# Batch 0 tile by tile through two adapters, another order of loads and weight halves, and swapped halves of the mix product

## What was changed

Batch 0 takes its tiles one by one through D, U, D, U (`FRONT`); the second adapter of batch 0 has its own weights, vectors and bias rows (`ws1`, `vec1`, `ubs1`) and its own place for the transposed tiles. The first Laplacian's additions move from POOL to DVE and stand in the slots. x is loaded first; the 4 rows of coefficients, then three quarters of W1 and one of W2, go through ACT's queue at once. The vectors g1 and be1 are loaded as rows and transposed on TensorE, and no longer in columns of single elements. Of the 16 chunks of W2, DVE subtracts the mean from 8 (with the scaling by g1 in the same instruction), POOL from 8; high and low halves of W2 are made four chunks at a time. In the mix product the half that multiplies the older state comes first, and only the second half waits for the transpose of the new one; the last mix product but one has its later steps one slot later.

```diff
+FRONT = (
+    dict(l=-8, t0=-7, d0=-6, u0=-5, t1=-4, d1=-3, u1=-2, t2=-1),
+    dict(l=-7, t0=-5, d0=-4, u0=-3, t1=-2, d1=-1, u1=0, t2=1),
+    dict(l=-5, t0=-3, d0=-2, u0=-1, t1=0, d1=1, u1=2, t2=3),
+    dict(l=-3, t0=-1, d0=0, u0=1, t1=2, d1=3, u1=4, t2=5),
+)
+def place_first():
+    for j, f in enumerate(FRONT):
+        SLOT[f["l"] - 1].append(("LP", 0, j))
+        SLOT[f["l"]].append(("L0", 0, j))
+        SLOT[f["t0"]].extend([("T", 0, 0, j), ("XG", 0, 0, j)])
+        SLOT[f["t1"]].append(("T", 1, 0, j))
+        SLOT[f["t1"] + 1].append(("XG", 1, 0, j))
+        SLOT[f["t2"]].append(("T", 2, 0, j))
+        SLOT[f["u0"]].append(("U", 0, 0, j))
+        SLOT[f["u1"]].append(("U", 1, 0, j))
+    for j, f in enumerate(FRONT):
+        SLOT[f["d0"]].append(("D", 0, 0, j))
+        SLOT[f["d1"]].append(("D", 1, 0, j))
...
-    at(11, ("MA", n))
-    at(12, ("MN", n))
-    at(13, ("MB", n))
-    at(15, ("ST", n))
+    c = int(n == NTILE - 2)
+    at(11 + c, ("MA", n))
+    at(12 + c, ("MN", n))
+    at(13 + c, ("MB", n))
+    at(15 + c, ("ST", n))
...
-    -22: [("W1", 0)], -20: [("W1", 1), ("W2L", 1)], -18: [("W1", 2), ("W2L", 2)], -16: [("W1", 3), ("W2L", 3)],
-    -12: [("CS", c) for c in range(4)], -11: [("CS", c) for c in range(4, 8)],
-    -10: [("CS", c) for c in range(8, 12)], -9: [("CS", c) for c in range(12, 16)],
-    -7: [("CA",), ("CB",), ("CM",)],
-    -6: [("CE", c) for c in range(4)], -5: [("CE", c) for c in range(4, 8)],
-    -4: [("CE", c) for c in range(8, 12)], -3: [("CE", c) for c in range(12, 16)],
-    -1: [("LO", c) for c in range(4)], 0: [("LO", c) for c in range(4, 8)],
-    1: [("LO", c) for c in range(8, 12)], 2: [("LO", c) for c in range(12, 16)] + [("SI",)],
+    -8: [("CW", 0), ("W2L", 1)], -7: [("W1", 0), ("UA", 0), ("W2L", 2)],
+    -6: [("UB", 0), ("W1", 1), ("LR", 1), ("W1L", 3), ("W2L", 3), ("BG",)],
+    -5: [("CW", 1), ("LU", 1)] + [("CS", c) for c in range(4)],
+    -4: [("UA", 1), ("W1", 2), ("B1",)] + [("CS", c) for c in range(4, 9)],
+    -3: [("UB", 1), ("LV", 1), ("LR", 2)] + [("CS", c) for c in range(9, 14)],
+    -2: [("W1", 3), ("CA",)],
+    -1: [("CM",)] + [("CG", c) for c in range(8, 12)] + [("CE", c) for c in range(4)] + [("CP", c) for c in range(8, 12)] + [("LH", 0)],
+    0: [("LO", 0)] + [("CG", c) for c in range(12, 16)] + [("CE", c) for c in range(4, 8)] + [("CP", c) for c in range(12, 16)] + [("LH", 1)],
+    1: [("LO", 1), ("LH", 2)], 2: [("LO", 2), ("LH", 3), ("SI",)], 3: [("LO", 3)],
...
+            load_x(0)
             for n, t in enumerate((id1, id2)):
                 sp.dma_start(ids[:, n], spread(t)).then_inc(s_ids, 16)
-            for n, t in enumerate((zx, zy, zr, alpha)):
-                sp.dma_start(cin[:, n], spread(t).to_broadcast([P, L])).then_inc(s_cin, 16)
-            load_x(0)
-            for dst, t in ((bg1[:, :, 0], be1), (bg1[:, :, 1], g1)):
-                sp.dma_start(dst, t.rearrange("(c p) -> p c", p=P)).then_inc(s_small, 16)
+            for n, t in enumerate((be1, g1)):
+                sp.dma_start(brow[16 * n:16 * n + 16], t.rearrange("(c p) -> c p", p=P)).then_inc(s_brow, 16)
...
-            act.wait_ge(s_small, 6 * 16)
-            act.wait_ge(s_coef, 7)
             for g in sorted(SLOT):
...
+                if e[0] == "CE":
+                    w = w2_raw[e[1]]
+                    dve.wait_ge(s_cs, 3)
+                    stt(w, w, bg1[:, e[1], 1:2], mean, ALU.mult, ALU.subtract, s_cen)
...
+            def first_lap(r):
+                a, c = lh[:, r % 2], xin[:, r + 1]
+                if r == 0:
+                    dve.wait_ge(xin_ld, 112)
+                dve.tensor_tensor(x1[:, r], xin[:, r], xin[:, r + 2], ALU.add).then_inc(l0v, 1)
...
-                    wait_turn(pe, 4, l, j)
...
-                    for h in range(2):
+                    for h in (1, 0):
+                        if h == 0:
+                            wait_turn(pe, 4, l, j)
```

More of the change, by code:

```diff
@@ L26 @@
 TAIL = 16
-SLOT = {g: [] for g in range(-24, NQ + TAIL)}
+SLOT = {g: [] for g in range(-9, NQ + TAIL)}
 def is_mix(n):
     return n // NT % EVERY == EVERY - 1
-FIRST = {0: (-5, -3, -1, 1), 1: (1, 2, 3, 4), 2: (-3, -2, 0, 1)}
+FIRST = {1: (1, 2, 3, 4), 2: (-3, -2, 0, 1)}
 def place_front(m):
@@ L48, in place_front @@
     at = lambda c, *events: SLOT[b + c].extend(events)
-    if m > 0:
-        at(0, ("LV", 2 * m))
+    at(2 * (m == 1), ("LV", 2 * m))
+    at(0, ("LU", 2 * m))
     at(1, ("CW", 2 * m))
     at(2, ("UA", 2 * m))
-    at(3, ("UB", 2 * m), ("D", 0, m), ("XG", 0, m, 0), ("LR", 2 * m + 1))
+    at(3, ("UB", 2 * m), ("D", 0, m, None), ("XG", 0, m, 0), ("LR", 2 * m + 1))
     for j in range(NT):
@@ L98, in place_mix @@
     at(10, ("MX", n))
-    at(11, ("MA", n))
-    at(12, ("MN", n))
-    at(13, ("MB", n))
-    at(15, ("ST", n))
-for _m in range(L):
+    c = int(n == NTILE - 2)
[3 more added lines that the diff above has]
+    at(15 + c, ("ST", n))
+for _c, _events in {-2: [("CS", 14), ("CS", 15)], -1: [("CB",)]}.items():
+    SLOT[_c].extend(_events)
+place_first()
+for _m in range(1, L):
     place_front(_m)
@@ L135, with down_of, ups_of, ups_before @@
 TURN = {e[1:]: i for i, e in enumerate(find("T"))}
-BANK = {e: i % 3 for i, e in enumerate(find(("D", "U")))}
+DOWN = {e[1:]: i for i, e in enumerate(find("D"))}
+UP = {e[1:]: i for i, e in enumerate(find("U"))}
+SHIFT = {e[1:]: i for i, e in enumerate(find(("XG",)))}
 BANK_USE = find(("D", "U"))
+BANK = {e: i % 3 for i, e in enumerate(BANK_USE)}
+def down_of(y, m, j):
+    return DOWN[y, m, j if m == 0 else None] + 1
+def ups_of(w):
+    return max(UP[w % 2, w // 2, j] for j in range(NT)) + 1
+def ups_before(w):
+    return 0 if w < 2 else ups_of(0 if w == 2 else w - 1)
 def build(nc, x, zx, zy, zr, id1, id2, alpha, dn_w1, dn_b1, up_w1, up_b1, ln_g1, ln_b1,
@@ L188, in build @@
         ones = sb("ones", [P, 2, P], F16)
-        ident = sb("ident", [2, 2])[:, :]
+        ident = sb("ident", [32, 32])[:, :]
+        brow = sb("brow", [32, P])
         cin = sb("cin", [P, 4, L])
@@ L194, in build @@
         tiny = sb("tiny", [P, 96])
-        dnb, eps, epsw = (tiny[:, n:n + 1] for n in range(3))
+        eps, epsw = tiny[:, 1:2], tiny[:, 2:3]
+        dnb = tiny[:, 58:60]
         wsm, sgn = tiny[0:4, 3:4], tiny[0:4, 56:57]
@@ L208, in build @@
         s_cin = sem("s_cin")
-        s_small = sem("s_small")
+        s_rows = sem("s_rows")
+        s_brow, s_bgt, s_bg1 = sem("s_brow"), sem("s_bgt"), sem("s_bg1")
         s_ids = sem("s_ids")
@@ L273, in spread, with tile_cols @@
             return t.rearrange("(a n) -> a n", a=1)
+        def tile_cols(j):
+            return slice(0, D) if j is None else slice(j * P, (j + 1) * P)
         def nth_out(n):
@@ L286, in build @@
         w1_raw = [xr[:, 1].rearrange("p a b -> p (a b)"), x3t.rearrange("p a b c -> p (a b c)").bitcast(F32),
-                  late[:, 16:20].rearrange("p a b -> p (a b)"), late[:, 10:14].rearrange("p a b -> p (a b)")]
+                  late[:, 16:20].rearrange("p a b -> p (a b)"), xr[:, 1].rearrange("p a b -> p (a b)")]
         wt_area = wts.rearrange("p a b c -> p (a b c)").bitcast(F32).rearrange("p (c d) -> p c d", d=D)
@@ L290, in build @@
         w2_raw = [w2_place[c // NT][:, c % NT] for c in range(FC)]
-        b1_raw = ft[0:2].rearrange("p a b c -> p (a b c)").bitcast(F32)
+        b1_raw = late[0:2, 12:16].rearrange("p a b -> p (a b)")
+        ws1 = late[:, 10:12].rearrange("p a b -> p (a b)").bitcast(F16).rearrange("p (u w d) -> p u w d", u=2, w=2)
+        vec1 = late[:, 12:14]
+        ubs1 = late[:, 1].bitcast(F16)[:, 0:D]
+        ws_of = lambda w: ws1 if w == 1 else ws
+        vec_of = lambda w: vec1 if w == 1 else vec
+        ubs_of = lambda w: ubs1 if w == 1 else ubs
+        ft_of = lambda t, m: ctp if (t, m) == (0, 1) else ft
         bt_raw = late[0:2, 10]
@@ L324, in load_vec, with load_up @@
                 i = pick(w)
-                wait(sp, xn_done, w * NT)
+                if w == 1:
+                    sp.wait_ge(s_b1, 1)
+                wait(sp, xn_done, ups_before(w))
                 for n, t in enumerate((ln_g[w % 2], ln_b[w % 2])):
-                    sp.dma_start(vec[:, n], t[bass.ds(i, 1)].to_broadcast([P, D])).then_inc(vec_ld, 16)
+                    sp.dma_start(vec_of(w)[:, n], t[bass.ds(i, 1)].to_broadcast([P, D])).then_inc(vec_ld, 16)
+            def load_up(w):
+                i = pick(w)
                 wait(sp, ubl_done, w)
+                if w >= 2:
+                    sp.wait_ge(relu_done, down_of(w % 2, w // 2 - 1, NT - 1))
                 for n, t in enumerate((up_b[w % 2], ln_b[w % 2])):
-                    sp.dma_start(ubr[2 * n:2 * n + 2], t[bass.ds(i, 1)].to_broadcast([2, D])).then_inc(vec_ld, 16)
-                sp.dma_start(dnb, dn_b[w % 2][bass.ds(i, 1)].rearrange("a p -> p a")).then_inc(vec_ld, 16)
+                    sp.dma_start(ubr[2 * n:2 * n + 2], t[bass.ds(i, 1)].to_broadcast([2, D])).then_inc(ubr_ld, 16)
```

(138 more changed lines are left out.)

71 lines of the change are left out of this document (32 added, 39 removed).

## The program it belongs to

```python
x = x + laplacian_terms(x, zX, zY, zR)                       # per batch
x = x + LN(h + relu(h @ Wd[id] + bd[id]) @ Wu[id] + bu[id])  # adapter 1, weights by id of the batch
x = x + LN(h + relu(h @ W1[id] + b1[id]) @ W2[id] + b2[id])  # adapter 2
# stage 4, batches in sequence
h   = LN(gelu(z @ W1 + b1), g1, be1)        # 512 -> 2048
phi = LN(h @ W2 + b2, g2, be2)              # 2048 -> 512
for l in range(16):
    s = (1 - a) * s + a * phi[l]
    if (l + 1) % 4 == 0:                    # mix
        s = LN(gelu(concat(s, s_list[-2]) @ Wt + bt), gt, bet)
    s_list.append(s)
x = x + stack(s_list)
```

## Where the time went without the edit

| | |
|---|---|
| time, median of 3 runs | 1895.91 us (1894.17 to 1899.45) |
| time of the profiled execution | 1893.15 us |
| its span | 1891.3 us |
| PE busy | 1717.2 us (91%) |
| DVE busy | 1357.8 us (72%) |
| POOL busy | 854.9 us (45%) |
| ACT busy | 793.7 us (42%) |
| up block, 12 matmuls of 128x512 at full clock | 2.59 us |

### One profiled run, no edit

One profiled execution on the slowest core, in us unless ns is written; L12 is line 12 of the kernel. 1 busy time (PEld: TensorE's weight loads), 2 busy tenths in 40 slices (PEclk: granted clock), 3 DMA queues, 4 the chain that ended last, 5 costly groups with the idle time before them and its releaser, 6 DMA issues.

```text
span 1891.3 us, 25252 instructions
## 1 busy us (share of the span) xinstructions
PE 1717.2 (91%) x7732; PEld 756.0 (40%) x7732; DVE 1357.8 (72%) x2026; ACT 793.7 (42%) x1787; POOL 854.9 (45%) x1083
## 2 busy tenths in 40 slices
PE   0637979999999999999999999999999999999996
PEld 0113334444444444444444444444444444444442
DVE  6566777868676786868677686868678686867433
ACT  3154434444444444444444444444444344444331
POOL 4193444545444454535445453545444454543112
PEclk9868989999999999999999999999999999999998
DMA  8406555465646456565545446566555556555321
GB/s 246 122 18 145 112 121 125 103 132 115 142 93 140 87 105 133 107 148 118 134 97 121 100 100 139 110 148 115 131 99 103 113 106 142 118 107 101 79 55 47
DMA packets 568051, 216.21 MB, mean 114 GB/s; under 512 B 520424, under 2 KB 536808, under 8 KB 565226
## 3 DMA queue, kind: packets, MB, share of 16 engines
q1 hardware_dynamic: 565228, 206.21, 51.6%
q10 hardware_dynamic: 2688, 8.39, 1.2%
HBM read 71.91 MB, written 16.78 MB: 47 GB/s over the span
## 4 chain that ended last, share of the span: by engine, by line
PE 42%; DVE 23%; POOL 12%; issue 11%; DMA 6%; SPq 3%; ACT 3%; DVEq 0%; POOLq 0%; ACTq 0%
PE hp L920 16%; PE phi L934 15%; POOL tiny L429 5%; DMA late<-late 4%; DVE late L682 4%; PE fp L985 4%; DVE tiny L717 3%; DVE y L682 3%; DVE hl L682 3%; PE fp L901 3%; DVE xr L682 3%; POOL lh L429 2%; PE fp L968 2%; POOL x L429 2%; POOL la L429 2%
## 5 line engine op out<-in xcount | busy, mean ns | idle before, releaser
L920 PE MATMUL hp<-w1s,x3t 128*128 128x512 f16 x3072 | 713.6, 382 | 55.1 <-DVE late L682 46.2
L934 PE MATMUL phi<-w2s,late 128*128 128x512 f16 x3072 | 712.9, 382 | 39.5 <-DMA late<-late 39.3
L429 POOL TENSOR_TENSOR tiny<-tiny 128x1 f32<-128x1 f32 x544 | 271.4, 499 | 885.0 <-DVE tiny L686 625.4
L920 PEld LDWEIGHTS hp<-w1s,x3t 128*128 128x128 f16 x3072 | 300.2, 99 | 432.2 <-DVE late L682 57.4
L934 PEld LDWEIGHTS phi<-w2s,late 128*128 128x128 f16 x3072 | 299.1, 98 | 416.7 <-DMA late<-late 58.8
L561 ACT ACTIVATE hp<-hp 128x512 f32<-128x512 f32 x256 | 148.9, 582 | 438.4 <-PE hp L922 437.4
L682 DVE SCALAR_TENSOR_TENSOR late<-hp,late 128x512 f16<-128x512 f32 x256 | 174.4, 681 | 74.0 <-ACT late L567 74.0
L682 DVE SCALAR_TENSOR_TENSOR xr<-y,tiny,xr 128x512 f32<-128x512 f32 x128 | 173.5, 1356 | 74.2 <-POOL tiny L429 74.2
L553 ACT ACTIVATE hl<-xr 128x512 f16<-128x512 f32 x128 | 80.5, 629 | 345.0 <-DVE xr L682 345.0
L553 ACT ACTIVATE late<-hp 128x512 f16<-128x512 f32 x256 | 152.8, 597 | 49.7 <-DMA late<-late 42.2
L567 ACT ACTIVATE late<-hp 128x512 f16<-128x512 f32 x256 | 151.6, 592 | 0.0
(11 more groups left out here) (104 smaller groups left out, 1716.5 us busy)
## 6 DMA issues: line engine op xcount, KB each, us to landing
xin<-in_x SPq DMA_DIRECT2D x16, 1024.0 KB
out<-xr SPq DMA_DIRECT2D x48, 256.0 KB, 2.9
wraw<-in_L_cond_W SPq DMA_DIRECT2D x32, 256.0 KB, 3.0
xin<-in_x SPq DMA_DIRECT2D x32, 252.0 KB
wraw<-in_L_cond_down_w SPq DMA_DIRECT2D x16, 256.0 KB, 2.8
wraw<-in_L_cond_up_w SPq DMA_DIRECT2D x16, 256.0 KB, 3.3
vec<-in_L_cond_ln_g SPq DMA_DIRECT2D x16, 256.0 KB
late<-in_L_cond_W ACTq DMA_DIRECT2D x4, 1024.0 KB, 15.1
```

Source lines behind the costliest of these rows:

```text
L429: pool.tensor_tensor(out_, a, b, op).then_inc(done, 1)
L920: pe.matmul(h, x3t[:, u, k, j * P:(j + 1) * P], w1s[:, v, k, cols], start=(k == 0 and u == 0 and v == 0), stop=False)
L934: last = pe.matmul(phi[:, n % 2], ht[:, q % 4, u, k], w2s[:, v, NT * fc + k], start=(fc == 0 and k == 0 and t == 0), stop=(fc == FB - 1 an ...
```

## Forecast, written ahead of the run

The prediction took TensorE to bound the middle, so only start and end could move: 1895.9 us less 42 us at the start (54 us less 12 us given back) and 6 us at the end gave 1848 us, between 1830 and 1872.

## Measured

Faster: a run takes 1.0% less time than it did.

The new kernel takes 1876.53 us (median of 4 runs, 1874.01 to 1877.53), the kernel before, run beside it, 1895.04 us. The ratio is 0.9896, with a 95% interval of 0.9877 to 0.9916: 18.5 us or 1.0% faster. That is less than half of the 48 us forecast, and above the range.

What follows compares the result with a forecast made beforehand.

Steps and rivals of the forecast that it cites:

- The first up block starts near 92 us, 54 us earlier: Start: the first up block, taken to stand at 145.7 us, moves to near 92 us through three estimated savings.
- Tile 0 through both adapters without the other three: 10 us: Start, ahead of the first up block: tile 0 passes both adapters without waiting for the other three tiles, 10 us saved.
- Entering the slots without waiting for the late vectors: 15 us: Start: ScalarE enters the slots without the late vectors, until then awaited to 36.9 us; estimated 15 us saved.
- GpSimd's run halved and put behind the first roots: 29 us: Start: GpSimd's mean subtractions from W2, 98.23 to 127.51 us, are halved and follow the first tile's roots; 29 us saved.
- 12 us given back between up blocks 0 and 5: Between up blocks 0 and 5: later tile passes, subtractions and halves of W2 cost 12 us, leaving 42 us gained.
- VectorE becomes the chain itself: Start: VectorE's added work, some 10 us, lengthens the start by 10 us, to about 1906 us; chance of slower 0.03.
- At the end 6 us: End: half the last 24 matmuls run ahead of the last state's transpose, whose copy skips the previous gelu; 6 us saved.
- In the middle nothing: Middle, 300 to 1860 us: TensorE is busy 1522 of 1560 us and hardly waits for the transpose; no gain.

## Review

### Why the prediction was wrong

**The main cause of what was measured.** The kernel is 18.5 us faster (1895.04 to 1876.53 us) because TensorE reaches the sixth of the 256 up blocks 19.6 us earlier; behind it 6.1 us are lost in the middle and 5.8 us won at the end, by one trace of each. Of these 19.6 us, the shared folding of W2 brings 6.1 us by itself (with it alone the kernel before took 1884.82 us), and together with the new order of loads and ScalarE's earlier entry 9.2 us (1881.50 us). Batch 0 tile by tile, with the first Laplacian inside the slots and another order of W1's quarters, brings the other 10.4 us, by the difference of the traces; these three were not separated. Two traces of kernels with the same start put this block 0.3 us apart; the rest of the kernel scatters by more, so whole times need not show the same shares. More doesn't come because VectorE now sets the pace from the first up block to the sixth: it is busy 57.81 of 67.10 us there, in the kernel before 46.74 of 62.30 us. Taking 6.5 us of its work out brought that block 6.1 us earlier (1867.11 us in all).

**"The first up block starts near 92 us, 54 us earlier": the step that failed.** The 92 us were nearly right, 87.81 us measured. The 145.7 us from which they were counted were not the first up block but the third. The first two blocks stood at 112.24 and 116.89 us; behind them TensorE waited 25.86 us for VectorE, and only then came the block at 145.7 us. So the first block came 24.4 us earlier and not 54 us: 33.5 us of the 54 us had never been ahead of it. Two of the three causes named for the 54 us don't touch that block either. With the new loads and entry alone it started 1.0 us earlier, with the new folding alone 3.1 us later, with both at 111.94 us, 0.3 us earlier. Block by block the story is 24.4 us, 31.1 us for the third, 19.6 us for the sixth.

**"Tile 0 through both adapters without the other three: 10 us": too small for the first block, near for the sixth.** With everything at the start changed but this, the first Laplacian in the slots and W1's order, the first block stayed where it was, so nearly all of its 24.4 us come from these three together. At the sixth block 10.4 us of it are left, since the other tiles' passes on VectorE now stand in between.

**"Entering the slots without waiting for the late vectors: 15 us": mis-sized.** With the loads and the entry changed alone, the kernel took 1891.55 us (ratio 0.9984), the sixth up block came 0.7 us earlier, and the first adapter product moved from 54.83 to 52.92 us. ScalarE no longer waited, but VectorE still had the whole Laplacian ahead of the slots and came to its first W1 half at 36.11 instead of 38.85 us. In the new kernel, where the Laplacian stands in the slots, the first and smaller adapter product starts at 35.75 us.

**"GpSimd's run halved and put behind the first roots: 29 us": mis-sized.** With only the folding of W2 changed (VectorE and GpSimd subtract eight chunks each), 6.1 us were gained at the sixth up block and 10.1 us in the whole time (1884.82 us). The 29.3 us from the first subtraction to the root behind the last hold 22.9 us of subtractions, of which half stay with GpSimd, and they were no wait of that length: VectorE did the adapter's passes in between and lost only 3.22, 2.01, 3.21 and 0.78 us waiting for GpSimd's roots, as the brackets show in the kernel before:

```profile
105.73 1.67 DVE L682 SCALAR_TENSOR_TENSOR xr<-y,tiny,xr 128x512 f32<-128x512 f32 x1 [3.22 <-POOL tiny L429]
...
114.00 1.68 DVE L682 SCALAR_TENSOR_TENSOR xr<-y,tiny,xr 128x512 f32<-128x512 f32 x1 [2.01 <-POOL tiny L429]
...
121.81 1.68 DVE L682 SCALAR_TENSOR_TENSOR xr<-y,tiny,xr 128x512 f32<-128x512 f32 x1 [3.21 <-POOL tiny L429]
...
128.84 1.68 DVE L682 SCALAR_TENSOR_TENSOR xr<-y,tiny,xr 128x512 f32<-128x512 f32 x1 [0.78 <-POOL tiny L429]
```

The length of a run in another engine's queue is not what its removal is worth; the waits that it ends are. And half of the work came back on VectorE, 6.5 us of it in the new kernel.

**"12 us given back between up blocks 0 and 5": the mechanism is right, the number agrees by luck.** From the first to the sixth block the lead falls from 24.4 to 19.6 us, by 4.9 us (unrounded). Only from the third block, which was taken for the first, does it fall by 11.6 us, from 31.1 us. The passes and the halves of W2 did move behind the first block, as said.

**"VectorE becomes the chain itself" was the strongest way to slower.** The mechanism is there, between the first and the sixth up block, without costing as much as was gained. A part of it is that VectorE and GpSimd hinder each other: with GpSimd's eight subtractions taken out, VectorE's halves of W2 took 2.28 us instead of 3.35 us, and the sixth block came 5.7 us earlier (1866.69 us in all). The Trainium skill, page "SBUF — State Buffer", section "Who interferes with whom", says that only the port pair shared by VectorE and GpSimd causes contention, as an exclusive lock. The same page of the Trainium skill adds in its section "SBUF: two separate sides" that a VectorE operation with two SBUF inputs takes part, against a GpSimd operation that reads SBUF. The trace agrees: instructions with two SBUF inputs lost some 0.9 to 1.1 us (four in a row 1.0 us together), and the one with an input in PSUM kept 0.68 us.

**"At the end 6 us": the waits did shrink, but 6 us is the best case.** The stretch behind the last up block is 5.8 us shorter in the profiled pair (36.3 and 30.5 us). Over all traces it takes 35.0 to 36.3 us in the four kernels with the old end and 30.5, 32.2 and 32.1 us in the three with the new one, so the gain is some 3 to 6 us. The waits are the steady part. Ahead of the last 24 matmuls TensorE waited 5.1 to 6.0 us for the last transpose in the four kernels with the old end, 3.50 us with only the steps of the last tile but one moved, and 2.57 us with the halves swapped as well; that last wait is ended by VectorE and no longer by the transpose. The group now starts 2.3 us behind the issue of that transpose, in the old order 3.2 us behind it, so its first half does run ahead, as said. How long the 24 matmuls take is the part that scatters: 7.69 us in the kernel before and 5.34 us in the new one, where each took the length that it has at 2.4 GHz, with 0.72 and 0.84 of full speed granted in that last stretch. In two other kernels with the new end and the same wait of 2.57 us they took 7.03 us (0.76 and 0.74 granted). With the old order of the halves it was 7.92 us (0.71) and the stretch 34.2 us, so the swap is worth 3.7 us against the new kernel's trace and 2.0 us against the other two. Of this 0.9 us are the shorter wait, and the rest is mostly the clock, which no run here controls. The moved steps were not undone by themselves; by the waits they are worth some 2 us.

**"In the middle nothing": open.** From the sixth to the last up block the new kernel took 6.1 us longer (1687.0 and 1680.9 us). Over the eight traces this stretch lies between 1680.0 and 1688.5 us, with 1682.9 us in the new kernel with the old order of halves, so the swap may cost something there or it may be the scatter of single executions; their whole times (1874.01 to 1877.53 and 1872.48 to 1877.35 us) overlap. TensorE's matmuls took the same in both kernels there (1627.9 and 1627.4 us busy); what grew are its waits, most of them for the transposes ahead of the W2 products (37.5 us, before 33.0 us), and the lead is lost a little at a time, with 17.0 us left at the middle of the kernel and 13.5 us at the last up block. Why was not settled.

### What to carry to other kernels

Before a gain is counted from an event, find the event's first instance in the whole trace: a pipeline may already have started and stalled, and the instance behind the stall is a later one. Compare kernels at several such marks, since the lead at the first up block (24.4 us) and at the sixth, where the start's work ends (19.6 us), differ, and only the later one counts. An engine's long run is worth the waits that it ends, not its length, and work moved to a nearly full engine costs its whole length there.

### What the runs showed that was not expected

The same idle time of 2.57 us ahead of the same last 24 matmuls was followed by 5.34 us in one kernel and by 7.03 us in two others (0.84, 0.76 and 0.74 of full speed granted in the last stretch). So 1.7 us of a stretch can come or go with the clock, and one trace of each kernel is not enough to price a change there. And 15.8 us of GpSimd's work cost 5.7 us through longer VectorE instructions, while VectorE's waits for GpSimd between the first and the sixth up block stayed the same without it (7.6 and 7.3 us): a view of waits alone doesn't show this cost.
